# Where VectorE reads x for units 1 to 3 of a compressed interaction network: PSUM or SBUF

### What does this kernel compute?

```python
e = jnp.stack([tbl_0[ids[:, 0]], ..., tbl_31[ids[:, 31]]], axis=1)
x0 = xk = e
for W in (W0, W1, W2):
    xk = relu(einsum('bmd,bhd,mhk->bkd', x0, xk, W))
    outs.append(sum(xk, axis=2))
z = concatenate(outs, axis=1)
h = relu(concatenate([z, dense_ctx], axis=1) @ W_top1 + b_top1)
y = relu(h @ W_top2 + b_top2) @ W_top3
```

### Which lines change?

For units 1 to 3, VectorE's multiplies in layers 2 and 3 read `x_pool` in SBUF, the copy that GpSimd reads, and wait for its semaphore. ScalarE no longer writes those x to PSUM, neither by four ReLU evictions nor by the copy; for (2, 0), and for x of (1, 0), everything stays as it was.

```diff
-X_FIRST = (1, 0), (2, 0), (2, 1), (2, 2), (1, 3), (2, 3)
...
-        x = {(1, 0): bank[1], (2, 0): bank[0], (1, 1): bank[3], (2, 1): bank[1],
-             (1, 2): bank[2], (2, 2): bank[0], (1, 3): bank[3], (2, 3): bank[2]}
+        x = {(1, 0): bank[1], (2, 0): bank[0]}
...
                 elif i == 0:
-                    dve.wait_ge(x_ready, X_AT[layer - 1, u] + 1)
+                    dve.wait_ge(*((x_pool_ready, X_AT[layer - 1, u] + 1) if u else (x_ready, layer - 1)))
                 if free:
                     dve.wait_ge(prod_free, free)
-                other = x0[u] if layer == 1 else x[layer - 1, u]
+                other = (x0[u] if layer == 1 else x_pool[layer - 1, u][:, :] if u else x[layer - 1, u])
...
-            def evict_x(layer, u):
-
-                finish_of(layer, u)
-                src = acc[ACC[layer, u]][:, 0:H]
-                for blk in range(2):
-                    for half in range(2):
-                        last = nc.scalar.activation(x[layer, u][K * half:K * half + K, blk * H:(blk + 1) * H],
-                                                    src[K * blk:K * blk + K, :], ACT.Relu)
-                last.then_inc(x_ready, 1)
-
...
-                elif (layer, u) in X_FIRST:
-                    evict_x(layer, u)
-                    evict_x_pool(layer, u)
                 elif layer < 3:
                     evict_x_pool(layer, u)
-                    act.wait_ge(x_pool_ready, X_AT[layer, u] + 1)
-                    nc.scalar.activation(x[layer, u], x_pool[layer, u][:, :], ACT.Copy).then_inc(x_ready, 1)
```

### What does the profiler show before the change?

One profiled execution on the slowest core, in us unless ns is written; L12 is line 12 of the kernel. 1 busy time (PEld: TensorE's weight loads), 2 busy tenths in 40 slices (PEclk: granted clock), 3 DMA queues, 4 the chain that ended last, 5 costly groups with the idle time before them and its releaser, 6 DMA issues.

```text
span 107.5 us, 1930 instructions; the slowest of 8 cores (105.6 to 107.5 us)
## 1 busy us (share of the span) xinstructions
PE 94.4 (88%) x732; PEld 56.4 (52%) x732; DVE 82.9 (77%) x115; ACT 42.3 (39%) x101; POOL 70.8 (66%) x64
## 2 busy tenths in 40 slices
PE   5977600599999999999999999999999999999992
PEld 2666500233332366446666566666566666456690
DVE  1594999081769993999999979999999994994220
ACT  0210000023959672993019593009593009500142
POOL 0776377401207995399999979999849993894000
PEclk9999985557999999999999999999999999999999
DMA  2998748017999999999999999996200000000000
GB/s 40 174 264 161 150 116 296 8 40 188 277 232 300 287 299 297 322 357 294 308 319 309 309 312 302 310 289 198 84 0 0 0 6 0 0 0 0 0 6 0
DMA packets 6923, 18.42 MB, mean 171 GB/s; under 512 B 2193, under 2 KB 3186, under 8 KB 5762
## 3 DMA queue, kind: packets, MB, share of 16 engines
q1 hardware_dynamic: 4946, 17.88, 56.0%
q10 hardware_dynamic: 1552, 0.31, 2.0%
q0 software_dynamic: 416, 0.11, 1.5%
HBM read 17.70 MB, written 0.59 MB: 170 GB/s over the span
## 4 chain that ended last, share of the span: by engine, by line
PE 52%; POOL 21%; issue 13%; DMA 8%; ACT 3%; SPq 1%; DVE 1%; POOLq 0%
PE acc L663 38%; POOL prod_pool L351 17%; DMA spread<-small 6%; PE bank L710 5%; POOL spread L359 3%; DMA spread<-table,ids_sb 2%; PE acc L761 2%; PE bank L657 1%; ACT x_pool L556 1%; PE bank L754 1%; PE bank L704 1%; PE acc L657 1%; ACT spread L605 1%; PE bank L698 1%; PE bank L751 1%
## 5 line engine op out<-in xcount | busy, mean ns | idle before, releaser
L415 DVE TENSOR_TENSOR prod<-spread,bank 128x512 f32<-128x512 f32 (+1 forms) x67 | 57.7, 925 | 5.0 <-ACT spread L605 2.2
L351 POOL TENSOR_TENSOR prod_pool<-spread,x_pool 128x512 f32<-128x512 f32 x40 | 49.8, 1284 | 13.3 <-ACT x_pool L556 12.6
L663 PE MATMUL acc<-prod,w 128*64 128x256 f32 x392 | 51.2, 382 | 0.6 <-DVE prod L415 0.2
L663 PEld LDWEIGHTS acc<-prod,w 128*64 128x64 f32 x392 | 27.0, 137 | 17.2 <-DVE prod L415 2.9
L663 PE MATMUL acc<-prod_pool,w 128*64 128x256 f32 x184 | 27.6, 382 | 0.4 <-POOL prod_pool L351 0.4
L359 POOL DMA_INDIRECT spread<-table,ids_sb x13 | 12.4, 956 | 7.4 <-issue 3.0
L663 PEld LDWEIGHTS acc<-prod_pool,w 128*64 128x64 f32 x184 | 12.7, 137 | 8.0 <-POOL prod_pool L351 2.0
L710 PE MATMUL bank<-zeros 128*128 128x512 bf16 x19 | 8.5, 631 | 8.8 <-issue 7.6
L537 ACT ACTIVATE bank<-acc 64x256 f32<-64x256 f32 x16 | 5.7, 357 | 22.0 <-PE acc L663 21.8
L556 ACT ACTIVATE x_pool<-acc 64x256 f32<-64x256 f32 x32 | 12.1, 379 | 1.7 <-PE acc L663 1.1
L710 PEld LDWEIGHTS bank<-zeros 128*128 128x128 bf16 x19 | 2.5, 143 | 13.2 <-issue 12.0
(11 more groups left out here) (56 smaller groups left out, 56.7 us busy)
## 6 DMA issues: line engine op xcount, KB each, us to landing
spread<-x_scratch SPq DMA_DIRECT2D x9, 1024.0 KB, 16.8
spread<-x_scratch SPq DMA_DIRECT2D x6, 512.0 KB, 17.7
w<-w SPq DMA_DIRECT2D x2, 512.0 KB
first<-x_scratch SPq DMA_DIRECT2D x3, 256.0 KB, 17.0
x_scratch<-xt SPq DMA_DIRECT2D x3, 192.0 KB, 3.0
spread<-small SPq DMA_DIRECT2D x2, 256.0 KB
w_top<-wt SPq DMA_DIRECT2D x1, 512.0 KB, 16.4
spread<-small SPq DMA_DIRECT2D x1, 480.0 KB
```

What stands on the lines that cost most here:

```text
L351: nc.gpsimd.tensor_tensor(prod_pool[:, k % POOL_SLOTS, :], tiles(u, t, 1)[:, 0, :], other[:, :], ALU.mult).then_inc(pool_ready, 1)
L415: nc.vector.tensor_tensor(prod[:, at * N:(at + count) * N].rearrange("p (t n) -> p t n", n=N), tiles(u, t, count), other.rearrange("p (a n ...
L663: last = nc.tensor.matmul(to[K * blk:K * blk + K, :], w, moving[:, blk * H:(blk + 1) * H], start=start, stop=stop)
```

### How long did it take before?

| | |
|---|---|
| time, median of 3 runs | 109.94 us (109.88 to 110.3) |
| time of the profiled execution | 109.3 us |
| its span, slowest core (core 7) | 107.5 us |
| spans of the eight cores | 105.6 to 107.5 us |
| PE busy | 94.4 us, 88% of the span |
| DVE (VectorE) busy | 82.9 us, 77% |
| POOL (GpSimd) busy | 70.8 us, 66% |
| ACT (ScalarE) busy | 42.3 us, 39% |

### What did the forecast say?

TensorE set the pace from 47 us, VectorE and GpSimd nearly full; with these two excluding each other, 39 plus 45.10 us gives 84 where 50 stood, up to 34 more, taken as some 30: 140 us, range 122 to 150.

### What happened to the run time?

Change in run time: +29.0%.

The changed kernel takes 141.54 us, the median of 4 runs (140.37 to 142.43), against 109.91 us before: a ratio of 1.290, 95% interval 1.284 to 1.296. The profiled execution took 142.01 us, with a span of 140.1 us on its slowest core, core 3; the spans of the eight cores go from 136.5 to 140.1 us.

The account below looks back on a forecast made before the run.

Parts of the forecast that it names:

- The main cause: Layers 2 and 3, units 1 to 3: VectorE's two-SBUF-operand multiplies and GpSimd's multiplies exclude each other, some 30 us more.
- The sum: From 47 to 97 us: VectorE's multiplies and GpSimd's work in turn, 84 us where 50 stood, up to 34 us more.
- VectorE's 39 us of these multiplies: VectorE's 42 multiplies of layers 2 and 3, units 1 to 3: 41.3 us, about 39 without the overlap of neighbours.
- GpSimd's 45.10 us: GpSimd's busy time between 47 and 97 us, added in full to VectorE's multiplies as if taken in turn.
- looser handovers: Turns between VectorE and GpSimd may be looser than strict, so some 30 us more was taken, not up to 34.
- A strict turn: VectorE's multiplies and GpSimd's work alternate without overlap, which gives the up to 34 us more.
- The prediction's rival: Both engines read side by side without delay, TensorE stays the limit: 109.5 us; chances given: faster 0.04, same 0.05.
- The gain that it and the forecast allowed for: 16 evictions and two copies taken from ScalarE, which has room: at most some tenths of a microsecond.
- GpSimd's earlier x: GpSimd's x comes about 1.4 us earlier in four of the stages; in the rival it trims a few waits.

### Why was the prediction right, and where its sum was off?

**The main cause, as forecast.** VectorE's multiplies with two operands in SBUF and GpSimd's multiplies, which read SBUF, shut each other out, and that is the whole cost of 31.6 us. With VectorE's second operand put back into PSUM, and nothing else of the change undone, the kernel took 109.6 us, 1.0006 times the time before (0.9986 to 1.0027). With the kernel before changed only in that VectorE's x lies in SBUF, in tiles that no other engine reads, it took 139.92 us. With the change in place and GpSimd writing zeros instead of its products, VectorE's multiplies from SBUF ran at 1216 and 685 ns and the kernel took 109.19 us. So it takes both: a second SBUF operand on VectorE, and reads of SBUF on GpSimd.

**The sum.** The prediction put VectorE's 39 us of these multiplies and GpSimd's 45.10 us one after the other, 84 us where 50 stood, took off some 4 us for looser handovers, and so forecast 140 us, 30 us more. The time is 141.54 us, 31.6 more. The total was right; the split was not. The term that was mis-sized is GpSimd's 45.10 us: it does not stand in VectorE's way with its full length. On core 4, where VectorE was busy 80.00 of 80 us, its 42 multiplies took 24 x 1.975 + 18 x 1.512 = 74.6 us, against 24 x 1.211 + 18 x 0.680 = 41.3 us at their old durations: 33.3 us of waiting, not 45.10. VectorE had some 2.6 us to spare on this core before (47.38 us busy of 50), and the core's span grew by 29.8 us (106.7 to 136.5). The rest of GpSimd's time ran beside VectorE's reductions and its multiplies that keep an operand in PSUM, which stayed at 1.21 us, and a little of it beside the others: where the two engines take turns, VectorE's two-tile multiplies start 2.21 us apart, less than 1.21 and 1.28 us together. The sum also left out VectorE's other work, some 8 us (47.30 - 39), which still has to run. One error took some 12 us too much and the other 8 us too little, and the 4 us taken off happen to be about the difference: that the total came so close is in part luck.

**The turns.** A strict turn, one instruction each, is only one of the patterns. On the core with the largest span one GpSimd multiply lay open for 9.46 us while VectorE ran nine in a row; TensorE, which takes the products in a fixed order, was busy 2.63 us of those 9.48. Two more of the eight cores had such a multiply. On the fastest core no GpSimd multiply took over 2.26 us. The two cores' spans are 140.1 and 136.5 us, so the pattern matters little beside the 30 us that both have lost. What decides between the patterns is not shown.

**The other side.** The prediction's rival, both engines reading side by side with TensorE as the limit at 109.5 us, fell with the measured time. The gain that it and the forecast allowed for, at most some tenths of a microsecond from evictions that ScalarE no longer makes, was not seen: with the operand in PSUM and those evictions gone the ratio is 1.0006. In that run TensorE was busy 50.25 of 51 us from 47 us, and in the last stage VectorE waited 1.62 us for its x and then multiplied for 5.81 us, just as before the change; GpSimd's earlier x shortens neither.

**TensorE's clock** was not in the prediction. On the slowest core the granted clock was 0.89 on average from 47 to 127 us. The rows of two pieces of it, the 9.5 us above and the stretch behind them (us, then busy us of PE, PEld, DVE, ACT and POOL, PEclk, DMA share, GB/s):

```profile
71.38:80.86 9.48, 2.63 (x24) 1.34 (x20) 8.34 (x9) 0.00 (x0) 9.48 (x2) 0.91 0.67 196
...
81.00:95.00 14.00, 14.00 (x106) 8.19 (x108) 8.05 (x6) 2.65 (x7) 13.69 (x10) 0.82 0.00 1
```

TensorE ran no matmul from 76 to 80 us. Then it had to catch up and was full of matmuls, at its lower level of 1.2 GHz until about 86 us and at 2.4 GHz after that, which gives the mean of 0.82. On the fastest core the clock stayed at 1.00 from 47 to 127 us, and that core lost some 30 us all the same. So the clock is not the cause of the loss; on the slowest core it fell in pauses that TensorE already had. What the lower clock added there is not shown.

**Who gets the port.** The Trainium skill, page "SBUF — State Buffer", section "Who interferes with whom", says that a VectorE instruction with two SBUF inputs contends with a GpSimd instruction that reads SBUF, and not with one that only writes it. The runs here agree on both halves: VectorE's two-tile multiply took 1975 ns in place of 1211 beside multiplies, and 1216 ns beside fills. The same page of the Trainium skill, in its section "SBUF: two separate sides", calls it an exclusive lock: whichever starts first gets the shared ports for the whole instruction, and "the other fully blocks". The 9.46 us of one GpSimd multiply agree with the blocking, and show that it can outlast by far the one VectorE instruction that came first.

### What carries over to other kernels?

Where VectorE and GpSimd both multiply for the same consumer, look at where the operands lie before you look at shares of busy time: a second SBUF operand on VectorE cost 31.6 us here, while the same operand in PSUM was free of it at the same 0.68 us per 512 elements. A copy that ScalarE makes into PSUM can therefore pay though it looks redundant, above all when ScalarE has idle time. In a trace, look at an instruction's shortest, median and longest duration: one form with 1259, 1714 and 9464 ns, like GpSimd's multiply here, is being held up, and is not slow.

### What had not been expected of the hardware

GpSimd can be held not for one VectorE instruction but for a whole run of them (9.46 us across nine), and the profile books the wait as busy time of the engine that waits: 73.6 us in 34 multiplies on one core, 2.20 us each, against 1.28 us for one that nothing holds up. So two engines that seem full may be one resource used in turn.
